# A third tap of the third tile by ScalarE and DMA instead of VectorE, in six strips of a depthwise convolution

**Trace summary.** One profiled execution on the slowest core, in us unless ns is written; L12 is line 12 of the kernel. 1 busy time (PEld: TensorE's weight loads), 2 busy tenths in 40 slices (PEclk: granted clock), 3 DMA queues, 4 the chain that ended last, 5 costly groups with the idle time before them and its releaser, 6 DMA issues.

```text
span 924.9 us, 9965 instructions; the slowest of 8 cores (919.8 to 924.9 us)
## 1 busy us (share of the span) xinstructions
PE 618.2 (67%) x3629; PEld 563.4 (61%) x3629; DVE 804.0 (87%) x939; ACT 409.4 (44%) x698; POOL 76.9 (8%) x83
## 2 busy tenths in 40 slices
PE   0155520000011059899998999999999999999997
PEld 0054420000010059799888998999999999998655
DVE  4677789888977945999999999999999999999894
ACT  0023310000001003255767677778778689775432
POOL 0000000000000000011032011030120020210001
PEclk9999999999999999999999999999999999999998
DMA  8999978999999920037499599698798898788907
GB/s 271 333 329 342 326 240 257 337 344 344 338 334 349 315 75 1 1 59 109 105 160 209 109 208 237 172 238 188 219 229 206 199 228 202 183 176 221 247 23 221
DMA packets 60484, 200.76 MB, mean 217 GB/s; under 512 B 27716, under 2 KB 29844, under 8 KB 41492
## 3 DMA queue, kind: packets, MB, share of 16 engines
q1 hardware_dynamic: 42340, 151.56, 49.8%
q0 software_dynamic: 18096, 48.57, 29.3%
HBM read 149.58 MB, written 25.36 MB: 189 GB/s over the span
## 4 chain that ended last, share of the span: by engine, by line
DVE 36%; PE 29%; DMA 18%; issue 12%; ACT 3%; SPq 1%; POOL 0%; DVEq 0%; ACTq 0%
DVE acc L1273 18%; DMA t_buf<-in_x_all 16%; DVE y L1165 8%; PE ps L680 5%; PE ps L748 5%; PE ps L802 4%; DVE tf L1236 3%; PE ps L711 3%; PE ps L713 3%; PE ps L712 3%; DMA acc<-tmp 2%; PE ps L696 2%; DVE y L1119 2%; DVE acc L1288 1%; DVE g L1322 1%
## 5 line engine op out<-in xcount | busy, mean ns | idle before, releaser
L1273 DVE SCALAR_TENSOR_TENSOR acc<-t_buf,taps,acc 128x2048 f32<-128x2048 f32 (+4 forms) x216 | 387.3, 1799 | 5.6 <-ACT acc L950 1.8
L1165 DVE BATCH_NORM_STATS2 y<-t_buf 128x6 f32<-128x512 f32 x366 | 223.7, 680 | 46.9 <-DMA t_buf<-in_x_all 41.3
L680 PE MATMUL ps<-dft_s,xt 128*128 128x128 f32 x822 | 132.7, 305 | 149.3 <-DMA xt<-in_x_px 149.3
L680 PEld LDWEIGHTS ps<-dft_s,xt 128*128 128x128 f32 x822 | 128.7, 220 | 155.8 <-DMA xt<-in_x_px 150.8
L711 PE MATMUL ps<-wi_hi,bx_hi 128*128 128x384 f32 x345 | 126.5, 367 | 1.5 <-DVE tf L1236 1.3
L843 ACT ACTIVATE bx_hi<-ps 128x384 fp32r<-128x384 f32 x115 | 56.7, 493 | 155.9 <-PE ps L680 152.6
L713 PE MATMUL ps<-wi_hi,bx_lo 128*128 128x384 f32 x345 | 116.8, 338 | 0.0
L712 PE MATMUL ps<-wi_lo,bx_hi 128*128 128x384 f32 x345 | 116.7, 338 | 0.0
L748 PE MATMUL ps<-dftt_s,tf 128*128 128x128 f32 (+1 forms) x816 | 107.6, 277 | 12.7 <-DVE tf L1236 12.7
L748 PEld LDWEIGHTS ps<-dftt_s,tf 128*128 128x128 f32 x816 | 103.9, 192 | 16.6 <-DVE tf L1236 16.5
L871 ACT ACTIVATE t_buf<-ps,beta 128x512 f32<-128x512 f32 (+1 forms) x102 | 69.8, 685 | 75.1 <-PE ps L748 74.9
(11 more groups left out here) (100 smaller groups left out, 803.1 us busy)
## 6 DMA issues: line engine op xcount, KB each, us to landing
t_buf<-in_x_all SPq DMA_DIRECT2D x88, 1024.0 KB, 15.5
xt<-in_x_px SPq DMA_DIRECT2D x68, 384.0 KB, 7.0
y<-in_x_own POOLq DMA_DIRECT2D x18, 1024.0 KB, 12.3
out<-y SPq DMA_DIRECT2D x18, 1024.0 KB, 6.6
tmp<-tmp POOLq DMA_DIRECT2D x12, 1024.0 KB, 8.0
acc<-tmp POOLq DMA_DIRECT2D x12, 1024.0 KB, 9.2
t_buf<-in_x_all SPq DMA_DIRECT2D x8, 256.0 KB, 13.2
y<-in_x_own POOLq DMA_DIRECT2D x3, 600.0 KB, 14.6
```

Of the source, the lines that this page charges most:

```text
L680: mm = nc.tensor.matmul(dft_bank(n)[:, k * P:(k + 1) * P], xt[:, u % XRING, q, k * P:(k + 1) * P], dft_s[:], start=(k == 0), stop=(k == KT ...
L1165: ins = nc.vector.bn_stats(bnst[:, at:at + 6], ring[:, n % RING, i * BN:(i + 1) * BN])
L1273: nc.vector.scalar_tensor_tensor(dst, src, weight, dst, ALU.mult, ALU.add).then_inc(tap[k], 1)
```

**Timings so far.**

- time, median of 3 (lowest, highest): 929.97 us (929.92, 931.55)
- the profiled execution: its own time, span of its slowest core: 926.69 us, 924.9 us
- VectorE (DVE) busy in the span: 804.0 us, 87%
- TensorE (PE) busy: 618.2 us, 67%
- ScalarE (ACT) busy: 409.4 us, 44%
- GpSimd (POOL) busy: 76.9 us, 8%
- ScalarE's gelu of tile 0 starts, in two strips that follow each other: 571.17 and 636.03 us, so a strip takes 64.86 us

**Task.**

```python
def _L0_conv_ref(x, fft_filter, w_in, w_dw, w_out):   # x: (2, 384, 256, 256)
    t = jnp.einsum('bchw,oc->bohw', x, w_in)           # 1x1 mixing
    tp = t.reshape(b, hid, hb, P, wb, P)               # 8x8 patches
    tf = jnp.fft.rfft2(tp, axes=(3, 5))
    tf = tf * fft_filter[None, :, None, :, None, :]
    tp = jnp.fft.irfft2(tf, s=(P, P), axes=(3, 5))
    t = tp.reshape(b, hid, h, w)
    t = jax.lax.conv_general_dilated(t, w_dw, window_strides=(1, 1), padding='SAME',
        feature_group_count=hid, dimension_numbers=('NCHW', 'OIHW', 'NCHW'))
    x1, x2 = (t[:, :hid // 2], t[:, hid // 2:])
    g = jax.nn.gelu(x1, approximate=False) * x2
    return jnp.einsum('bchw,oc->bohw', g, w_out)
...
# _gn: normalisation over 32 groups of channels
return x + _L0_conv_ref(_gn(x), L0_conv_fft_filter, L0_conv_w_in, L0_conv_w_dw, L0_conv_w_out)
```

**Patch.** In the six windows the tap (1, 0) of tile 2 leaves VectorE's list. ScalarE makes it as a third product, in the slot that the second product held, after the first sum in `tmp` has landed; GpSimd issues one more DMA, which adds it to that sum; the add into `acc` and the first product of tile 0 wait for both sums. The two taps of a tile are taken in the other order, the semaphore counts follow, and ScalarE's and VectorE's lists are laid out anew.

```diff
@@ -256,7 +256,8 @@
 
 
 
-DMA_TAPS = {2: ((0, 1), (0, -1)), 0: ((0, 1), (0, -1))}
+DMA_TAPS = {2: ((0, -1), (0, 1), (1, 0)), 0: ((0, -1), (0, 1))}
+DMA_PRODUCTS = sum(map(len, DMA_TAPS.values()))
 DMA_WINDOWS = range(2, NW - 3)
 SUM_IN = {2: 0, 0: 1}
 TMPS = 2
@@ -277,7 +278,13 @@
 def products_made(w, tile, i):
 
 
-    return 4 * dma_before(w) + list(DMA_TAPS).index(tile) * 2 + i + 1
+    return DMA_PRODUCTS * dma_before(w) + (0 if tile == 2 else len(DMA_TAPS[2])) + i + 1
+
+
+def sums_before(w, tile):
+
+
+    return (len(DMA_TAPS[tile]) - 1) * dma_before(w)
 
 
 def vector_first(w):
@@ -617,14 +624,15 @@
                 pool.wait_ge(pool_step, fences[0])
                 nc.gpsimd.tensor_tensor(pool_s[:, 1:2], pool_s[:, 0:1], pool_s[:, 0:1], ALU.add).then_inc(pool_step, 1)
 
-            def add_pair(w, k):
+            def add_pair(w, k, i):
 
                 if not dma_taps(k, w):
                     return
 
-                pool.wait_ge(tmp_ready, products_made(w, k, 1))
+                pool.wait_ge(tmp_ready, products_made(w, k, i))
+                wait(pool, pair_in[k], (sums_before(w, k) + i - 1) * 16)
                 fence()
-                pool.dma_start(tmp_of(w, k, 0), tmp_of(w, k, 1), accum_op=ALU.add).then_inc(pair_in[k], 16)
+                pool.dma_start(tmp_of(w, k, 0), tmp_of(w, k, i), accum_op=ALU.add).then_inc(pair_in[k], 16)
 
             def add_taps(w, k):
 
@@ -632,15 +640,16 @@
                     return
 
                 pool.wait_ge(tap[k], taps_before(k, w + 1))
-                pool.wait_ge(pair_in[k], dma_before(w + 1) * 16)
+                pool.wait_ge(pair_in[k], sums_before(w + 1, k) * 16)
                 fence()
                 pool.dma_start(acc[:, k, *area(w)], tmp_of(w, k, 0), accum_op=ALU.add).then_inc(tap_in[k], 16)
 
             for S in range(NW + 1):
-                add_pair(S, 2)
+                add_pair(S, 2, 1)
+                add_pair(S, 2, 2)
                 add_taps(S, 2)
                 add_x(S - 1, 0)
-                add_pair(S, 0)
+                add_pair(S, 0, 1)
                 add_taps(S, 0)
                 add_x(S - 1, 1)
                 add_x(S - 1, 2)
@@ -959,11 +968,15 @@
                     if (k, i) == (2, 0):
                         act.wait_ge(emptied, t_there(w))
                         wait(act, halo_ready, win_strip(w) * KT)
-                        wait(act, pair_in[0], dma_before(w) * 16)
+                        wait(act, pair_in[0], sums_before(w, 0) * 16)
+                    elif (k, i) == (2, 1):
+                        wait(act, tap_in[0], dma_before(w) * 16)
                     elif k == 2:
-                        wait(act, tap_in[0], dma_before(w) * 16)
+                        act.wait_ge(pair_in[2], (sums_before(w, 2) + 1) * 16)
+                    elif i == 0:
+                        act.wait_ge(pair_in[2], sums_before(w + 1, 2) * 16)
                     else:
-                        act.wait_ge((pair_in if i == 0 else tap_in)[2], dma_before(w + 1) * 16)
+                        act.wait_ge(tap_in[2], dma_before(w + 1) * 16)
                 _, src, weight = dw_ops(w, k)[1][i]
                 rows = half_rows(w, h)
                 ins = nc.scalar.activation(tmp_of(w, k, i)[:, rows], src[:, rows], ACT.Copy, scale=weight)
@@ -1026,7 +1039,7 @@
                 c0, c1, c2 = (halves(center, w, k) for k in range(KT))
                 if w in TENSOR_WINDOWS:
                     c1 = [lambda n=n, w=w: evacuate_taps(w, n) for n in range(len(chunks(w)))]
-                m = [halves(product, w, k, i) for k in DMA_TAPS for i in range(2)]
+                m = [halves(product, w, k, i) for k in DMA_TAPS for i in range(len(DMA_TAPS[k]))]
                 g0, g2nd = halves(gelu, w, 0), halves(gelu, w, 2)
                 h0, h1, h2 = (whole(halo, S, k) for k in range(KT))
                 if w == 0:
@@ -1077,9 +1090,9 @@
                     )
                 else:
                     between = (
-                        (m[0], l1, m[1][:1], m[1][1:], []),
-                        (c0, [], m[2][:1], m[2][1:], []),
-                        (m[3], c1, g2nd[:1], g2nd[1:], []),
+                        (m[0], l1, m[1][:1], m[1][1:], c0),
+                        (m[2][:1], m[2][1:], [], m[3][:1], m[3][1:]),
+                        (c1, m[4][:1], m[4][1:] + g2nd[:1], g2nd[1:], []),
                         (h0 + h1, h2, l2, g0[:1], g0[1:]),
                     )
                 for p in range(PARTS):
@@ -1299,7 +1312,7 @@
                 if w >= NW - 3:
                     return c, a, [lambda: product(2), lambda: product(0)]
                 if w >= 2:
-                    return c + a + b[:4], b[4:], [lambda: product(2), lambda: product(0)]
+                    return c + a + b[:5], b[5:], [lambda: product(2), lambda: product(0)]
                 ops = a[:-2]
                 for n in range(2):
                     ops += a[len(a) - 2 + n:len(a) - 1 + n] + c[n:n + 1]
```

**Predicted.** The prediction took the serial chain of products and DMA sums that ScalarE awaits as the bound: 54.0 us against 50.2, so strips of about 68.8 us, six costing 23 us, plus a few for stalls and DMA: 955 us, range 938 to 970.

**After the run.** Change in run time: +3.2%.

The kernel after the change takes 959.26 us (958.45 to 961.65, 4 runs) against 929.94 us before (929.78 to 931.55, 4 runs): 29.3 us more, a ratio of 1.0316 with a 95% interval of 1.0294 to 1.0337. It lies in the forecast range. All ratios compare executions in which neither die fell behind the other at a lower clock; in one execution of the kernel with the new places alone (layout_only, 960.63 us) one die did, and its ratio leaves it out.

The account below looks back on a forecast made before the run.

Parts of the forecast that it names:

- a chain that ScalarE has to wait for in its order: Tile 2's second product to tile 0's gelu, through both tmp slots: 54.0 us after the change, 50.2 before.
- 68.8 us for a strip: Each of six strips: 65.00 us grows by the chain's extra 3.8 us; six strips cost 23 us.
- 21.8 us from the first sum of tile 2 to its add into `acc`: Tile 2: sum in tmp 8.0, half products with evacuations 3.8, second sum 8.0, small GpSimd operation 2.0 us.
- 13.0 us (9.2 and 3.8): Between tiles 2 and 0: add into acc lands in 9.2 us, two half products with evacuations take 3.8 us.
- 10.0 us (8.0 and 2.0): Tile 0: sum in tmp takes 8.0 us, the small GpSimd operation ahead of the add into acc about 2 us.
- The last part: Tile 0's add into acc, 9.2 us, then gelu to next strip's second product, 14.7 us, full of ScalarE work, unable to shrink.
- 2 us that were added for stalls and traffic: Allowance for ScalarE's stalls before evacuations TensorE needs and fuller DMA engines, said to add "a few more".
- The relief of VectorE: One VectorE tap of 2.35 us per strip removed; by engine sums alone a strip could gain 1.3 us.
- The other side: Adds land early enough, each strip falls by up to 1.3 us to TensorE's load, about 922 us; faster 0.13.

Follow-up runs that it names:

- layout_only: Changed kernel without the third product and third sum, tap back on VectorE, new order and places kept; 928.39 us against 931.44 us before, ratio 0.9965.

**Why the prediction was right.**

- **The sign and the cause.** The forecast was 955 us, 938 to 970, since the third product and the third sum lengthen a chain that ScalarE has to wait for in its order; measured 959.26 us against 929.94. The main cause is the third sum, standing in series in that chain: with the third product and its wait but without the third sum the kernel took 929.55 us against 928.20 (1.0011), and the sum makes that 1.0316. A strip grew from 65.1 to 71.3 us on average, while TensorE's busy time in 65 us fell from 63.74 us to between 58.60 and 60.27 us. That time in the chain costs without any added work or traffic was shown by a bare delay of about 22.5 us in each of the six strips, which cost 133.6 us, 22.3 a strip. In one strip of the changed kernel the DMA engines moved nothing for 6 us between the two sums of tile 2 (677.5 to 683.5 us; the kernel before has a pause of about 3 us there), so that stretch was not short of bandwidth.
- **Where the extra goes.** In one strip of each kernel, read from GpSimd's timeline (from 586.09 us before, from 669.46 us after), the way from the first sum of tile 2 to its add into `acc` grew from 13.10 to 22.38 us, the two later parts by 1.9 and 2.65 us, and the last part, from the add of tile 0 to the next strip's first sum, gave back 6.7 us of slack: +9.28 + 1.88 + 2.65 - 6.70 = +7.11 us. On average over five strips it is +10.1 + 1.35 + 1.3 - 6.6 = +6.2 us.
- **The terms that were too small.** The prediction counted 68.8 us for a strip (its own terms give 68.7); the mean was 71.3. It had 21.8 us from the first sum of tile 2 to its add into `acc`, and the mean was 23.2; 13.0 us (9.2 and 3.8) from there to the sum of tile 0, and the mean was 14.1; 10.0 us (8.0 and 2.0) from there to its add, and the mean was 11.4. The last part was counted too long (9.2 + 14.7 = 23.9 us against 22.7), since ScalarE's part of it was taken to be full. In the strip from 669.46 us the sum of tile 0 took 10.5 us to land where 8.0, the median before, was used, and the small GpSimd operation ahead of that sum, 2.15 us there, had been left out of the chain. By its sum the prediction was 6 us too low; that it came out only 4 us too low is owed to 2 us that were added for stalls and traffic without a sum behind them.
- **The relief of VectorE was judged right, and is worth nothing here.** The other side was that the adds land early enough and each strip falls to TensorE's 63.74 us. With the third product but not the third sum, VectorE's load fell from 63.89 to 61.26 us in 65, and the strip stayed at 65.5 us: TensorE was 63.42 us busy, and a stop of 3.8 us of ScalarE reached it as 1.3 us.
- **Traffic has a share that is not settled.** 1 MB per strip that nobody waits for, sent to DRAM, cost 8.8 us (1.0098). In the other direction, the third sum cut to an eighth of its bytes still cost 20.5 us (1.0232) on the slowest core, though only 11.8 us by the median of all cores (939.4 us against 927.6), and the third sum at full size without the third product cost 15.3 us (1.0177). Less traffic also means an earlier landing in these runs, so how the 29 us divide between serial order, longer landings and traffic was not isolated.
- **Not in the prediction: TensorE's clock.** Behind a stop of TensorE of 4.10 us the granted clock was 0.69 over the next 10 us, and six matmuls that took 0.83 us in the kernel before took 1.48. Over the span the same 3629 matmuls kept TensorE busy 630.2 us instead of 618.2. Over the five strips from the first sum of the first to that of the sixth, TensorE's idle time grew from 11.3 to 27.2 us and its busy time from 314.4 to 329.3 us, which together is the loss of 30.9 us. Not all of the longer busy time is the clock: with the third sum but no third product the longest stop of TensorE in the strips was 2.1 us, the granted clock over five strips was 1.00, and the busy time still grew by 5.1 us. No run held the clock apart. The Trainium skill, "TensorE: Matmul & The Clock Gate", Part 1, says that an idle array falls to 1.2 GHz and returns to 2.4 GHz when it works on; the trace agrees, as the low stretch of this kernel (0.69) follows the stop of 4.10 us.
- The Trainium skill, "DMA: Bandwidth & Descriptors", Anatomy of one DMA, fits a DMA issued by GpSimd as about 2.0 us and bytes over 436 GB/s, which for 1 MB would be about 4.4 us, as an estimate. The trace shows 8.6 us at the median for the sums in tmp, in the kernel's own traffic, and the measurement decides; with the third sum cut to an eighth of its bytes that sum took 2.8 us in one strip and 6.2 in another.

**What to carry to other kernels.**

An operation moved from a full engine to a DMA is priced by the chain that it joins, not by the work that it frees: write down the cycle of waits of one strip (issue, landing, who may only then go on, next issue), see which part of it has slack, and set the new link against that slack. Here it was 6.7 us, while the link took 9.3 us and the rest of the chain grew by another 4.5 us. A product that accumulates through a reused buffer puts one landing ahead of each further term, and an engine that executes in order carries every one of these waits into the work that it does for others; where those others are nearly full, a long wait is not made up (here a stop of 24.4 us of ScalarE left TensorE idle for 21.0 us, one of 3.8 us for 1.3 us).

**What the runs showed that was not expected.**

- A chain of 40 GpSimd operations on 128x1 elements, each waiting for the one before it, took 22.71 us, 0.57 us each, though a single one with nothing ahead of it shows as 0.18 us.
- The loss of the parts does not add up: the product 0.11%, the sum 1.77%, both 3.16%. In one strip of each kernel, the product alone left the way from the first sum of tile 2 to its add about as long as before (12.93 us against 13.10) and the sum alone made it 21.18 us; with both it was 22.38 us and the later parts were longer too. Why both together cost 29 us and not 17 was not isolated further; stops of TensorE of over 4 us, with a low clock behind them, are in the trace with both and not in those of the parts.
- The new places of the operations without the third tap made the kernel faster, 0.9965 (0.9952 to 0.9978). ScalarE no longer stopped ahead of the second product of tile 0, where it had stopped for 2.67 us, but no strip was shorter by that (64.88 us against 64.85) and the profiled spans are the same (925.0 and 924.9 us), so where the 0.35% come from stays open.
- A delay of 22.5 us ahead of the add of tile 2 showed as 22.3 us in the time although the cycle had slack. TensorE stood still for 21.0 us of it in one strip, and from 655 to 690 us its granted clock was 0.71. Over five strips TensorE's idle time was 111.7 us in place of 11.3 and its busy time 326.3 us in place of 314.4; whether the lower clock is all of the latter was not tried.
- With the third sum cut to an eighth of its bytes the cores of one execution took from 930.0 to 949.8 us; with the whole sum they took from 952.7 to 957.5 us. The time of the slowest core then says little of a typical one.
